# Attention scores of head groups 2 and 3 of block 0: from row strips in the kept projections to stacks loaded from DRAM scratch, with every engine's order written anew

## The chip, the cores and the metric

One Trainium2 chip, all 8 cores. Each core runs the same program on one sequence of the batch of 8, and the cores don't talk to each other. The metric is the device time of the slowest core in microseconds (us). Three runs of the kernel before took 376.48, 376.96 and 377.06 us; the median is 376.96 us.

## The reference

One layer on `x` (8, 1024, 512) and a context of the same shape, all in fp32:

```python
x = x + attention(layernorm(x), ctx, ctx)     # 16 heads of 32, window of 128 keys to either side
x = x + ffn(layernorm(x))                     # 16 experts of 128, the 4 best of a token count
# attention
q = Q @ Wq + bq;  k = K @ Wk + bk;  v = V @ Wv + bv
scores = einsum('bhqd,bhkd->bhqk', q, k) / sqrt(32)
scores = where(|key - query| <= 128, scores, -1e9);  probs = softmax(scores)
out = einsum('bhqk,bhkd->bhqd', probs, v) @ Wo + bo
# ffn: relu(x @ keys[e]) @ values[e], weighted by the gate of expert e, summed over experts
```

## The kernel before

**Numbers.** Every fp32 operand is split into a high and a low part in the fp32r format, and each product is three matmuls: high by high, high by low, low by high (`PRODUCTS`).

**Blocks, groups, units.** A core's 1024 tokens are two blocks of 512 queries; a block is four tiles of 128. The 16 heads are four groups of 4. A *stack* `st` is one group of one block (0 to 3 are groups 0 to 3 of block 0, 4 to 7 those of block 1), and a *unit* `u` is one head of one query tile: 16 units a stack, 128 in all. A unit is: scores (TensorE, 384 keys, 256 in the first and last tile) -> mask and maximum (VectorE, L888) -> exp (ScalarE, L769) -> reciprocal (VectorE) -> normalise (GpSimd, L700) -> three transposes on TensorE (`turn`, L1133) -> copy to SBUF (`move`, L537 on ScalarE or L539 on VectorE) -> product with V (`pv`, L1153). Then follow the output projection (L1172), the second layer norm, the router, and for each of two blocks 16 experts: `hidden` (L1210) and `value` (L1242).

**Jobs.** The projections of q and k (12 matmuls of 512 columns for each group and half, L1077), of v (12 for each tile, L1087) and the transposes of normalised x (`tx`, L1065) are jobs. For each but v, ScalarE rounds the bank to the high part (`round`, L753), VectorE subtracts it for the low part (`evac`, L863). Startup jobs run first: four k groups of context half 0 interleaved by weight piece (L1019), the k groups of half 1, `tx` 0 to 3, q groups 0 and 1. The rest (`FILL_JOBS`) are put between the units. Long jobs are issued in three parts of four matmuls.

**Two ways to the scores.** Block 0 is computed from `kq`, which keeps q and k with 32 features of each of the 4 heads of a group on 128 partitions. A head's contraction is 32 rows, so four heads sit in four row strips of the array: `score_rows` (L1119) issues 12 matmuls, 3 products by 4 heads, for 4 units. Block 1 comes from a *stack*: the same q and k, written to DRAM scratch and read back with three copies of a head's 32 features one above the other (high, high, low of q against high, low, high of k), so that one matmul with 96 rows gives a unit's three products (L1100). Two stack buffers lie over `kq`, which must be free by then.

**Stores and loads, all on the queue of SP.** The k groups of half 1 go to `k_stage` (2 slots), which lies where the single `q_stage` will be. `store` (L617 to L623): for half 0 an edge of 128 keys to scratch; for half 1 an edge to `kq` (L621) and the whole to scratch (L623). A k group can't be rounded before the copy that left its slot has landed. `load_stack` (L637) has six transfers, three of q (256 KB) and three of k (320 KB). Other work of the queue in that stretch: the second half of x (`load_tokens`, L577, which waits for both halves of the low part of Wv), Wo (`load_weight`), bias and scale (`load_rest`), the residual and the experts' weights (L656, L659).

**Order.** Each engine's instructions come from one list: every step has a time in the table `TIMES`, and `all_steps` sorts by it. The times are no waits; they only set in which order an engine issues its steps. `MOVED_BY_ACT` says which unit's move is ScalarE's.

Of the kernel before, what the change touches and what calls it, by code (L numbers as in the profile page):

```python
# [7 lines left out]
F32 = mybir.dt.float32  # L8
# [5 lines left out]
P = 128  # L14
# [12 lines left out]
ROW_UNITS = GROUPS * GROUP  # L27
# [29 lines left out]
FILL_JOBS = (("v", 0), ("v", 1), ("v", 2), ("v", 3), ("v", 4),  # L57
             ("q", 2, 0), ("q", 3, 0), ("tx", 4), ("tx", 6), ("tx", 5), ("tx", 7), ("q", 0, 1), ("q", 1, 1), ("v", 5),
# [3 lines left out]
SCORES_ON_THREE = 84  # L62
# [7 lines left out]
        "job": (52, 753, 1166, 1441, 1510, 1578, 1647, 1716, 1807, 1899, 1991, 2082, 2174, 2268, 2312, 2355, 2447,  # L70
# [4 lines left out]
        "c_hi": (298, 763, 933, 989, 1116, 1188, 1260, 1725),  # L75
        "c_lo": (497, 829, 1034, 1099, 1182, 1254, 1443, 1790),
        "round": (1536, 1599, 1667, 1977, 2034, 2286, 2343, 2391, 2810, 2867, 2914, 3291, 3387, 3656, 6228, 7226,
        7535, 7760, 8004, 8234, 8809, 9654, 11675, 12505),
        "evac": (1885, 1951, 2017, 2083, 2149, 2520, 2632, 2737, 2882, 2948, 3008, 3364, 3459, 3821, 4013, 4814, 5177,
        5814, 6240, 6300, 7299, 7598, 7823, 8080, 8311, 8890, 9726, 10196, 10670, 11074, 11886, 12587),  # L80
        "store": (1963, 2029, 2095, 2161, 2227, 2598, 2960, 3442, 8969, 9804, 11964, 12665),
        "load_weight": (9016, 9851),
        "weight": (370, 710, 880, 1317, 1882, 2091, 3101, 3196, 11072, 11780),
        "weight_lo": (436, 776, 946, 1382, 1991, 3067, 3209, 3526, 11764, 11952),
        "load_rest": (12011,),
        "load_tokens": (3657, 3704),
        "ln_stats": (1509, 1610, 2318, 2419, 4277, 5076, 5446, 5548),
        "ln_rstd": (1622, 1723, 2431, 2532, 4487, 6084, 6138, 6833),
        "ln_apply": (1711, 2215, 2586, 2692, 6122, 6565, 6611, 7244),
        "sel_split": (2274,),  # L90
        "score": (3641, 3992, 4401, 4783, 5214, 5783, 6279, 6617, 6983, 7361, 7781, 8276, 8854, 9276, 9773, 10226,
# [5 lines left out]
        "mask": (3718, 3752, 3786, 3887, 4086, 4134, 4181, 4229, 4494, 4609, 4657, 4705, 4877, 4925, 4980, 5028, 5290,  # L97
# [7 lines left out]
        "exp": (3763, 3813, 3863, 3932, 4144, 4205, 4266, 4327, 4553, 4668, 4837, 4897, 4958, 5019, 5080, 5370, 5430,  # L105
# [7 lines left out]
        "invert": (3921, 4073, 4412, 4419, 4753, 4972, 5718, 5725, 6019, 6184, 6367, 6758, 6766, 6903, 7365, 7373,  # L113
# [4 lines left out]
        "norm": (3941, 3986, 4092, 4137, 4431, 4541, 4597, 4653, 4772, 4828, 4992, 5048, 5737, 5793, 5849, 5905, 6039,  # L118
# [7 lines left out]
        "turn": (4076, 4098, 4485, 4506, 4714, 4747, 4867, 4900, 5280, 5312, 5714, 5747, 5867, 5900, 6210, 6243, 6363,  # L126
# [7 lines left out]
        "move": (4378, 4427, 4542, 4576, 4767, 4799, 5141, 5178, 5332, 5365, 5767, 5800, 5973, 6027, 6286, 6323, 6656,  # L134
# [73 lines left out]
        "logits": (15164, 26995),  # L208
        "logits_evac": (15367, 27197),
        "logits_turn": (15554, 27522),  # L210
        "logits_sum": (15602, 27863),
        "router_exp": (15807, 27895),
        "route": (15868, 16068, 16252, 27888, 28112, 28358),
}
# [1065 lines left out]
```

## Time and profile before

| | |
|---|---|
| median of three runs | 376.96 us |
| the profiled execution's own time | 375.25 us |
| its span (first to last instruction of the slowest core) | 373.5 us |
| spans of the eight cores | 372.1 to 373.5 us |
| granted clock of TensorE | 0.999 to 1.0 on every core |
| TensorE matmuls | 366.3 us busy, 2182 instructions |
| VectorE, ScalarE, GpSimd busy | 279.4, 193.2, 181.8 us |
| DMA | 42.69 MB |

The profile is of one execution. Its own time is 1.7 us under the median of the three runs, and 1.75 us of it lie outside the span. A matmul's record runs from its start to a modelled end and overlaps the next one's, so what a group of matmuls costs the engine is read from the start of one group to the start of the next.

### The profile page before, as it was taken

The page shows a single profiled execution, that of the slowest core. Times are in us where ns is not written, and L with a number is a line of the kernel's source. Part 1 is how long each engine was busy: PE and PEld are TensorE (multiplying, and loading weights), DVE is VectorE, ACT ScalarE, POOL GpSimd, SP SyncE. Part 2 cuts the span into 40 slices and gives each one's busy share as a digit, 9 for nine tenths or more (in the row PEclk, how much of TensorE's full clock was granted, in tenths as well). Part 3 has the DMA queues.
Part 4 walks back from the last instruction along what each step waited for, and adds up shares of the span by engine and source line. Part 5 has one row for each costly group of instructions (what it writes and reads, how often), then busy time and mean ns, then how long its engine had stood idle before and what let it go on. Part 6 is the DMA issues. An engine that isn't in the chain of part 4 may idle for free.

```text
span 373.5 us, 6957 instructions; the slowest of 8 cores (372.1 to 373.5 us)
## 1 busy us (share of the span) xinstructions
PE 366.3 (98%) x2182; PEld 290.2 (78%) x2182; DVE 279.4 (75%) x733; ACT 193.2 (52%) x482; POOL 181.8 (49%) x230
## 2 busy tenths in 40 slices
PE   8999999999999999999999999999999999999995
PEld 5787777668687887678887886888878888888884
DVE  1796899988779998888878776556878666566566
ACT  3655575999768867767456463112233223133220
POOL 2342245555424785737466556352553643455250
PEclk9999999999999999999999999999999999999999
DMA  8994600001897792922223324131332524442303
GB/s 203 296 327 162 170 2 3 1 2 36 197 238 169 218 234 78 207 73 84 85 58 88 84 78 149 36 106 29 84 88 83 141 87 111 114 109 61 135 34 112
DMA packets 23956, 42.69 MB, mean 114 GB/s; under 512 B 2800, under 2 KB 5104, under 8 KB 23920
## 3 DMA queue, kind: packets, MB, share of 16 engines
q1 hardware_dynamic: 23056, 40.68, 39.7%
q10 hardware_dynamic: 864, 1.57, 1.1%
q8 instruction: 18, 0.29, 0.3%
q14 instruction: 18, 0.15, 0.1%
HBM read 34.90 MB, written 6.82 MB: 112 GB/s over the span
## 4 chain that ended last, share of the span: by engine, by line
PE 85%; DMA 5%; DVE 3%; ACT 2%; issue 1%; SPq 1%; POOL 1%; DVEq 0%; ACTq 0%; POOLq 0%
PE bank L1210 23%; PE bank L1242 23%; PE bank L1133 9%; PE bank L1087 6%; PE bank L1077 5%; PE bank L1172 5%; PE bank L1153 4%; PE bank L1119 3%; PE bank L1100 2%; DMA x<-x_dram 2%; DMA k_raw<-L_xattn_Wk_dram 2%; PE bank L1019 1%; DMA k_scratch<-k_stage 1%; PE bank L1190 1%; PE bank L1182 1%
## 5 line engine op out<-in xcount | busy, mean ns | idle before, releaser
L700 POOL TENSOR_SCALAR probs<-probs,row_inv 128x384 f32<-128x384 f32 (+1 forms) x128 | 71.8, 578 | 65.8 <-DVE row_inv L897 65.7
L996 DVE SCALAR_TENSOR_TENSOR x<-bank,gates,x 128x512 f32<-128x512 f32 x127 | 89.4, 744 | 15.1 <-PE bank L1242 14.6
L769 ACT ACTIVATE probs<-neg_scores,neg_max 128x384 f32<-128x384 f32 (+1 forms) x128 | 74.6, 587 | 9.7 <-DVE neg_max L888 7.6
L718 POOL TENSOR_TENSOR values_lo<-raw_expert,values_hi 128x512 fp32r<-128x512 f32 x32 | 41.6, 1299 | 60.2 <-ACT values_hi L807 60.2
L888 DVE CUSTOM_DVE_ANT_0 neg_scores<-bank,window 128x384 f32<-128x384 f32 (+1 forms) x128 | 62.9, 518 | 8.0 <-PE bank L1100 4.5
L815 ACT ACTIVATE active_hi<-bank 128x512 fp32r<-128x512 f32 x32 | 19.1, 596 | 69.5 <-PE bank L1210 65.0
L1210 PE MATMUL bank<-x_t_hi,keys_hi 128*128 128x512 f32 x128 | 50.6, 396 | 0.0
L718 POOL TENSOR_TENSOR keys_lo<-raw_expert,keys_hi 128x512 fp32r<-128x512 f32 x32 | 41.4, 1294 | 19.0 <-ACT keys_hi L807 19.0
L1133 PE MATMUL bank<-ident,probs 128*128 128x128 f32 x352 | 50.5, 276 | 0.0
L1242 PE MATMUL bank<-values_hi,active_hi 128*128 128x512 f32 x127 | 50.2, 396 | 0.0
L1210 PE MATMUL bank<-x_t_hi,keys_lo 128*128 128x512 f32 x128 | 49.9, 390 | 0.0
L1210 PE MATMUL bank<-x_t_lo,keys_hi 128*128 128x512 f32 x128 | 49.9, 390 | 0.0
L1242 PE MATMUL bank<-values_hi,active_lo 128*128 128x512 f32 x127 | 49.5, 390 | 0.0
L1242 PE MATMUL bank<-values_lo,active_hi 128*128 128x512 f32 x127 | 49.5, 390 | 0.0
L1133 PEld LDWEIGHTS bank<-ident,probs 128*128 128x128 f32 x352 | 40.6, 141 | 9.6 <-issue 2.9
L974 DVE SCALAR_TENSOR_TENSOR active_lo<-bank,active_hi 128x512 fp32r<-128x512 f32 x32 | 22.1, 689 | 33.8 <-ACT active_hi L815 33.7
L537 ACT COPY probs_t<-bank 128x384 f32<-128x384 f32 (+1 forms) x69 | 30.4, 455 | 28.5 <-PE bank L1133 28.3
L539 DVE COPY probs_t<-bank 128x384 f32<-128x384 f32 (+1 forms) x59 | 29.8, 513 | 4.4 <-PE bank L1133 3.4
L807 ACT CAST values_hi<-raw_expert 128x512 fp32r<-128x512 f32 x32 | 19.8, 619 | 16.8 <-PE bank L1242 16.8
L1210 PEld LDWEIGHTS bank<-x_t_hi,keys_lo 128*128 128x128 f32 x128 | 24.0, 188 | 5.2
L1242 PEld LDWEIGHTS bank<-values_hi,active_lo 128*128 128x128 f32 x127 | 23.8, 188 | 5.1
L1242 PEld LDWEIGHTS bank<-values_hi,active_hi 128*128 128x128 f32 x127 | 23.9, 188 | 5.0 <-issue 0.4
(132 smaller groups left out, 627.3 us busy)
## 6 DMA issues: line engine op xcount, KB each, us to landing
raw_expert<-L_ffn_keys_dram SPq DMA_DIRECT2D x32, 256.0 KB, 2.8
raw_expert<-L_ffn_values_dram SPq DMA_DIRECT2D x32, 256.0 KB, 2.7
stack_k<-k_scratch SPq DMA_DIRECT2D x12, 320.0 KB, 8.5
stack_q<-q_scratch SPq DMA_DIRECT2D x12, 256.0 KB, 4.7
c_raw<-ctx_dram SPq DMA_DIRECT2D x8, 256.0 KB, 7.0
x_in<-x_dram SPq DMA_DIRECT2D x4, 512.0 KB, 7.7
k_scratch<-k_stage SPq DMA_DIRECT2D x4, 512.0 KB, 4.0
q_scratch<-q_stage SPq DMA_DIRECT2D x4, 512.0 KB, 4.7
```

Source lines behind the costliest of these rows:

```text
L537: eng.copy(dst, src).then_inc(pt_by_act, 1)
L539: eng.tensor_copy(dst, src).then_inc(pt_by_dve, 1)
L700: pool.tensor_scalar(p, p, row_inv[:, u % RING:u % RING + 1], 1.0, ALU.mult, ALU.mult).then_inc(normed, 1)
L718: pool.tensor_tensor(split_w[what][1][:, n % 2, :], raw_expert[number % NRAW][:], split_w[what][0][:, n % 2, :].bitcast(F32), ALU.subtract ...
L769: act.activation(probs[:, u % RING, lo:hi], neg_scores[:, u % NSM, lo:hi], ACT.Exp, bias=neg_max[:, u % RING:u % RING + 1], scale=-1.0, ac ...
L888: dve.tensor_tensor_reduce(out=neg_scores[:, u % NSM, lo:hi], in0=bank[score_ring(u)][:, lo:hi], in1=window[:, lo:hi], scale=-SCALE, scala ...
L974: dve.scalar_tensor_tensor(out=active[1][:, n % 2, :], in0=hidden_bank[:], scalar=0.0, in1=active[0][:, n % 2, :].bitcast(F32), op0=ALU.ma ...
L996: dve.scalar_tensor_tensor(out=x2[blk][:, t, :], in0=bank[value_ring(n * TB + t)][:], scalar=gates[:, blk, t, e:e + 1], in1=x2[blk][:, t, ...
L1087: last = pe.matmul(dst[:], c_t[s][:, t // TB, c, t % TB * P:t % TB * P + P], w["v"][a][:, c, :], start=(m == 0), stop=(m == 3 * C - 1))
L1133: last = pe.transpose(bank[turn_ring(u)][:, col:col + P], probs[:, u % RING, col:col + P], ident[:])
L1210: last = pe.matmul(hidden_bank[:], split_w["keys"][a][:, n % 2, c * P:c * P + P], x2_t[blk][s][:, c, :], start=(c == 0 and m == 0), stop=( ...
L1242: last = pe.matmul(bank[value_ring(number)][:], active[a][:, n % 2, t * P:t * P + P], split_w["values"][v][:, n % 2, :], start=(m == 0), s ...
```

## The change

**Which units.** Only groups 0 and 1 of block 0 keep the strips (8 `score_rows`, before 16); units 32 to 63 get a stacked matmul each. 96 matmuls (24 of them 256 columns wide, the others 384) become 32. Stack buffers are now taken by `(st + 1) % 2`, so stack 2 lies over groups 2 and 3 of `kq` and stack 3 over groups 0 and 1. The four banks of units 0 to 63 are the same as before.

**Transfers.** q of groups 2 and 3 of block 0 goes through `q_stage` to scratch (2 new stores of 512 KB). k of half 0 is stored by `store_first`: an edge for groups 0 and 1 as before, the whole 512 keys for groups 2 and 3 (512 KB in place of 128 KB). The edge from `k_stage` to `kq` is dropped for groups 2 and 3. There are six stack loads, before four: 12 more transfers. Both scratch tensors have rows of 1024 numbers.

**Waits.** Stack 2 waits for the stores of k half 0 (groups 2, 3), of k half 1 and of q of its group; stack 3 also for all 32 strip units; later ones, as before, for the end of the stack two before.

```diff
-ROW_UNITS = GROUPS * GROUP
+ROW_UNITS = 2 * GROUP
-FILL_JOBS = (("v", 0), ("v", 1), ("v", 2), ("v", 3), ("v", 4),
-             ("q", 2, 0), ("q", 3, 0), ("tx", 4), ("tx", 6), ("tx", 5), ("tx", 7), ("q", 0, 1), ("q", 1, 1), ("v", 5),
+FILL_JOBS = (("v", 0), ("v", 1), ("q", 2, 0), ("v", 2), ("v", 3), ("q", 3, 0), ("v", 4),
+             ("tx", 4), ("tx", 6), ("tx", 5), ("tx", 7), ("q", 0, 1), ("q", 1, 1), ("v", 5),
...
+        def staged(q, g, half):
+            return half == 1 or (q == "q" and g >= 2)
...
-                        if half == 0:
-                            sp.dma_start(home[:, :, 0:P], kq[:, g, :, BLK - P:BLK].bitcast(F32)).then_inc(edge_stored, 16)
-                        else:
-                            slot = stage_slot(q, stage_number(*args))
-                            if q == "k":
+                        slot = stage_slot(q, stage_number(*args))
+                        if q == "k" and g < 2:
...
+                        sp.dma_start(home, stage[q][:, slot].bitcast(F32)).then_inc(stored[q][slot], 16)
+                    elif kind == "store_first":
+                        g = args[0]
+                        first = BLK - P if g < 2 else 0
+                        sp.wait_ge(job_free, nth("evac", "k", g, 0))
+                        home = qk_scratch["k"][:, g * P:g * P + P, first:BLK].rearrange("a p n -> p a n")
+                        sp.dma_start(home, kq[:, g, :, first:BLK].bitcast(F32)).then_inc(k0_stored[g], 16)
...
+                        sp.wait_ge(k0_stored[g], 16)
+                        wait_stored(sp, "k", stage_number("k", g, 1))
+                        wait_stored(sp, "q", stage_number("q", g, blk))
+                        if st == 2:
+                            sp.wait_ge(k0_stored[3], 16)
+                        elif st == 3:
+                            for first in range(2):
+                                sp.wait_ge(k0_stored[first], 16)
+                            sp.wait_ge(scores, ROW_UNITS)
+                        else:
+                            sp.wait_ge(scores, (st - 1) * GROUP)
```

**Orders.** All of `TIMES` is new. What the sorted tables give, where they differ most:

```
SP before:  store k00 k10 k20 k30 k01 k11 k21 k31, load_tokens 2 3, store q01, Wo 0, load_stack 4,
            store q11, Wo 1, load_stack 5, keys 0, store q21, load_rest, load_res 0, store q31,
            keys 1, values 0, keys 2, load_stack 6, load_stack 7, values 1, keys 3, values 2
SP after:   store k01 k11, load_tokens 2 3, store k21 k31, store_first 0 1 2 3, store q20, load_stack 2,
            store q30, load_rest, load_stack 3, store q01, Wo 0, Wo 1, load_stack 4, store q11, load_stack 5,
            store q21, load_res 0, store q31, keys 0, keys 1, values 0, keys 2, load_stack 6,
            values 1, keys 3, values 2, load_stack 7
ScalarE before: c_hi 0, Wk 0, Wk 1, c_hi 1, Wk 2, c_hi 2, c_hi 3 ... round k00 k10 k20, c_hi 7, Wq 0, round k30 k01
ScalarE after:  c_hi 0, Wk 0, c_hi 1, Wk 1, c_hi 2, Wk 2, c_hi 3 ... round k00, c_hi 7, round k10 k20 k30 k01, Wq 0
VectorE before: ... evac k01, x apply 1, sel_split, x stats 2 3, evac k11, x apply 2, evac tx0, x apply 3, evac tx1, k21, tx2, tx3
VectorE after:  ... x apply 0 1, evac k01, x stats 2 3, x apply 2 3, evac k11, tx0, tx1, k21, tx2, tx3
TensorE after, from q of group 2 to the first stacked unit: v 2, turn 8 9, strips 16, turn 10 11, v 3 (with strips 20
            and turn 12 13 inside), q group 3, turn 14 15, strips 24, turn 16 17, v 4 (with pv 0 0 to 0 2, strips 28
            and turn 18 to 21 inside), then score 32, turn 22, score 33, turn 23, score 34, score 35
```

(`k01` is k of group 0, half 1; `strips 16` are units 16 to 19.)

## Rows read from the trace of the kernel before

**Rows 1.** The page: busy time (share of the span) xinstructions of each engine.
```profile
PE   366.3 (98%) x2182; PEld 290.2 (78%) x2182; DVE 279.4 (75%) x733; ACT 193.2 (52%) x482; POOL 181.8 (49%) x230
```

**Rows 2.** Busy time by stretch: engines, granted clock, DMA share, GB/s.
```profile
60.00:85.00 25.00, 24.93 (x256) 17.00 (x252) 22.85 (x81) 20.94 (x62) 15.22 (x29) 1.00 0.01 2
```

**Rows 3.** The chain that ended last, in order of time: start, length, what.
```profile
2.09 6.54 DMA k_raw<-L_xattn_Wk_dram
...
9.88 1.30 POOL c_t_lo L424
...
24.36 5.25 DMA k_scratch<-k_stage
...
42.95 2.77 PE bank L1087 x12
```

**Rows 4.** The page's DMA issues: KB each, median us to landing.
```profile
k_scratch<-k_stage SPq DMA_DIRECT2D x4, 512.0 KB, 4.0
```

**Rows 5.** Who TensorE's matmuls waited for.
```profile
PE bank L1065 <- DVE x_in L858: 0.4, 1, 0.4
...
PE bank L1077 <- DVE x_t_lo L877: 0.3, 1, 0.3
```

**Rows 6.** Instructions in order of time, startup: start, length, engine, line, operation.
```profile
15.39 0.69 DVE L834 TENSOR_TENSOR wk_lo<-k_raw,wk_hi 128x512 fp32r<-128x512 f32 x1 [1.33 <-ACT wk_hi L742]
```

**Rows 7.** TensorE in order of time, startup.
```profile
16.39 0.39 PE L1019 MATMUL bank<-c_t_hi,wk_lo 128*128 128x512 f32 x1
```

**Rows 8.** TensorE in order of time, strips of 384 keys between transposes.
```profile
58.69 0.82 PE L1133 MATMUL bank<-ident,probs 128*128 128x128 f32 x6
59.44 0.80 PE L1119 MATMUL bank<-kq 32*128 32x384 f32 x12
...
61.11 0.39 PE L1077 MATMUL bank<-x_t_lo,wq_hi 128*128 128x512 f32 x1
```

**Rows 9.** TensorE in order of time, six transposes between jobs.
```profile
86.85 0.82 PE L1133 MATMUL bank<-ident,probs 128*128 128x128 f32 x6
...
87.74 0.39 PE L1077 MATMUL bank<-x_t_hi,wq_lo 128*128 128x512 f32 x1
```

**Rows 10.** TensorE in order of time, three stacked scores after six transposes.
```profile
112.29 0.82 PE L1133 MATMUL bank<-ident,probs 128*128 128x128 f32 x6
112.87 0.77 PE L1100 MATMUL bank<-stack_k,stack_q 96*128 96x384 f32 x3
...
113.72 0.39 PE L1077 MATMUL bank<-x_t_lo,wq_hi 128*128 128x512 f32 x1
```

**Rows 11.** TensorE in order of time, strips of 256 keys.
```profile
37.74 0.39 PE L1077 MATMUL bank<-x_t_hi,wq_lo 128*128 128x512 f32 x1
38.06 0.62 PE L1119 MATMUL bank<-kq 32*128 32x256 f32 x12
...
38.94 0.39 PE L1087 MATMUL bank<-wv_lo,c_t_hi 128*128 128x512 f32 x1
```

**Rows 12.** TensorE in order of time, three stacked scores of 256 keys.
```profile
124.58 0.52 PE L1100 MATMUL bank<-stack_k,stack_q 96*128 96x256 f32 x3
124.94 0.82 PE L1133 MATMUL bank<-ident,probs 128*128 128x128 f32 x6
```

**Rows 13.** The queue of SP in order of time: q of group 0, then stack 4.
```profile
91.52 0.37 SPq L623 DMA_DIRECT2D q_scratch<-q_stage  x1
...
97.38 1.37 SPq L637 DMA_DIRECT2D stack_k<-k_scratch  x3
```

**Rows 14.** DMA issues of 96 to 100 us: KB each, median us to landing.
```profile
stack_k<-k_scratch SPq DMA_DIRECT2D x3, 320.0 KB, 7.7
```

**Rows 15.** TensorE in order of time: end of q of group 0, first unit of stack 4.
```profile
89.45 0.39 PE L1077 MATMUL bank<-x_t_hi,wq_lo 128*128 128x512 f32 x1
...
108.89 0.77 PE L1100 MATMUL bank<-stack_k,stack_q 96*128 96x384 f32 x3
```

**Rows 16.** The stack_k transfers: time to landing.
```profile
DMA to landing us min/median/max: 6.4/8.5/9.9
```

More of the change, by code:

```diff
@@ L69 @@
 TIMES = {
-        "job": (52, 753, 1166, 1441, 1510, 1578, 1647, 1716, 1807, 1899, 1991, 2082, 2174, 2268, 2312, 2355, 2447,
[4 rows of a table removed]
[L75 to L87, printed above, removed]
@@ new lines @@
+        "c_hi": (298, 620, 800, 952, 1116, 1188, 1260, 1562),
+        "c_lo": (497, 686, 866, 1054, 1182, 1254, 1443, 1676),
+        "round": (1505, 1618, 1675, 1732, 1979, 2254, 2311, 2359, 2694, 2751, 2798, 3180, 3271, 3540, 4935, 6118,
+        7353, 7590, 7841, 8061, 8582, 9422, 11461, 12266),
+        "evac": (1610, 1742, 1808, 1975, 2133, 2578, 2644, 2704, 2766, 2832, 2892, 3252, 3343, 3670, 3897, 4698, 5066,
+        5655, 6069, 6191, 6970, 7425, 7658, 7903, 8126, 8664, 9494, 10059, 10460, 10829, 11573, 12348),
@@ new lines @@
+        "store": (2211, 2656, 3635, 3682, 5144, 6269, 8742, 9573, 11651, 12426),
+        "store_first": (3729, 3776, 3823, 3870),
+        "load_weight": (8789, 8836),
+        "weight": (370, 710, 880, 1317, 2036, 2131, 2990, 3085, 10835, 11618),
+        "weight_lo": (436, 932, 993, 1382, 2145, 2995, 3098, 3410, 11639, 11753),
+        "load_rest": (6316,),
+        "load_tokens": (3541, 3588),
+        "ln_stats": (1509, 1874, 2199, 2300, 4244, 4869, 5453, 5554),
+        "ln_rstd": (1622, 1987, 2379, 2433, 4516, 5495, 6193, 7367),
@@ new lines @@
+        26570, 27291, 27810, 28411, 28975, 29503, 30070, 30615, 31162, 31692, 32256, 32806, 33282, 33830, 34379,
+        34995, 35540, 36018),
+        "value": (16230, 16299, 16464, 16532, 16874, 16942, 17375, 17443, 17608, 17677, 17985, 18054, 18327, 18395,
[8 rows of a table added]
+        "add": (16325, 16394, 16568, 16634, 17139, 17252, 17470, 17538, 17703, 17772, 18089, 18155, 18457, 18523,
[8 rows of a table added]
+        "final": (28225, 28424, 34465, 34843, 36421, 36487, 36553, 36584),
+        "res_bias": (12651, 12777, 13325, 13899, 21931, 23138, 23264, 25366),
@@ L214 @@
+        "out_evac": (12855, 13232, 13731, 14306, 23107, 23608, 24582, 26012),
[6 rows of a table added]
+        "logits": (14925, 27028),
+        "logits_evac": (15128, 27230),
+        "logits_turn": (15346, 27349),
+        "logits_sum": (15400, 27550),
+        "router_exp": (15433, 27583),
+        "route": (15529, 15975, 16159, 27641, 27871, 28055),
 }
@@ L220, in streams @@
     runs = [(n, t) for n in range(RUNS) for t in range(TB)]
-    stored = [job for job in JOBS if job[0] == "k" or job[0] == "q" and job[2]]
+    stored = [job for job in JOBS if job[0] == "k" and job[2] or job[0] == "q" and (job[2] or job[1] >= 2)]
     def of(kind, names):
@@ L238, in streams @@
         "round": of("round", [job for job in JOBS if job[0] != "v"]), "evac": of("evac", JOBS), "store": of("store", stored),
+        "store_first": of("store_first", range(GROUPS)),
         "load_weight": of("load_weight", HALVES[8:]), "weight": of("weight", HALVES), "weight_lo": of("weight_lo", HALVES),
@@ L246, in streams @@
         "norm": of("norm", units), "turn": of("turn", units), "move": of("move", units),
-        "load_stack": of("load_stack", range(GROUPS, STACKS)),
+        "load_stack": of("load_stack", range(2, STACKS)),
         "pv": of("pv", [(st, k) for st in range(STACKS) for k in PV_TILES[st // GROUPS]]),
@@ L273, in build_kernel @@
     weight_in = {"q": wq, "k": wk, "v": wv, "o": wo}
-    qk_scratch = {q: nc.dram_tensor(f"{q}_scratch", (2, D, n), F32, kind="Internal").ap() for q, n in (("q", BLK), ("k", KEYS))}
+    qk_scratch = {q: nc.dram_tensor(f"{q}_scratch", (2, D, SEQ), F32, kind="Internal").ap() for q in "qk"}
     items = all_steps()
@@ L374, in build_kernel @@
         stage = {"k": k_stage, "q": q_stage}
-        edge_stored = sem("edge_stored")
+        k0_stored = [sem(f"k0_stored{g}") for g in range(GROUPS)]
         stored = {"k": [sem(f"k_stored{i}") for i in range(NKSTAGE)], "q": [sem(f"q_stored{i}") for i in range(NQSTAGE)]}
@@ L455, in job_bank, with all_staged @@
             return bank[job_ring(nth("job", *job) - 1)]
+        def staged(q, g, half):
+            return half == 1 or (q == "q" and g >= 2)
+        def all_staged(q):
+            return [it[1:] for it in items if it[0] == "store" and it[1] == q and staged(*it[1:])]
         def stage_number(q, g, half):
-            mine = [it for it in items if it[0] == "store" and it[1] == q and it[3] == 1]
-            return mine.index(("store", q, g, half))
+            return all_staged(q).index((q, g, half))
         def split_home(q, g, half, part):
-            if half == 0:
+            if not staged(q, g, half):
                 first = KEYS if q == "q" else 0
@@ L472, in wait_stored @@
         def wait_stored(eng, q, number):
-            copies = 2 if q == "k" else 1
-            eng.wait_ge(stored[q][stage_slot(q, number)], 16 * copies * (number // len(stored[q]) + 1))
+            slot = stage_slot(q, number)
+            leaving = [2 if job[0] == "k" and job[1] < 2 else 1 for job in all_staged(q)[slot:number + 1:len(stored[q])]]
+            eng.wait_ge(stored[q][slot], 16 * sum(leaving))
         def unit(u):
@@ L614, in _ @@
                         sp.wait_ge(job_free, nth("evac", *args))
[L615 to L624 removed]
+                        home = qk_scratch[q][:, g * P:g * P + P, half * BLK:half * BLK + BLK].rearrange("a p n -> p a n")
+                        slot = stage_slot(q, stage_number(*args))
+                        if q == "k" and g < 2:
+                            sp.dma_start(kq[:, g, :, BLK:KEYS].bitcast(F32), stage[q][:, slot, :, 0:P].bitcast(F32)).then_inc(stored[q][slot], 16)
+                        sp.dma_start(home, stage[q][:, slot].bitcast(F32)).then_inc(stored[q][slot], 16)
[5 more added lines that the diff above has]
+                        sp.dma_start(home, kq[:, g, :, first:BLK].bitcast(F32)).then_inc(k0_stored[g], 16)
                     elif kind == "load_stack":
@@ L627, in _ @@
                         blk, g = divmod(st, GROUPS)
-                        for q in "qk":
-                            wait_stored(sp, q, stage_number(q, g, 1))
-                        sp.wait_ge(edge_stored, 16 * GROUPS)
-                        sp.wait_ge(scores, (st - 1) * GROUP if st > GROUPS + 1 else (st - GROUPS + 1) * GROUP * 2)
+                        sp.wait_ge(k0_stored[g], 16)
[9 more added lines that the diff above has]
+                            sp.wait_ge(scores, (st - 1) * GROUP)
                         for q, parts_of in (("q", (0, 0, 1)), ("k", (0, 1, 0))):
+                            first, count = (blk * BLK, BLK) if q == "q" else (first_key(blk), KEYS)
                             for r, part in enumerate(parts_of):
-                                src = qk_scratch[q][part, g * P:g * P + P, :]
-                                sp.dma_start(stack[st % 2][q][DK * r:DK * r + DK].bitcast(F32),
-                                             src.rearrange("(h p) n -> p h n", p=DK)).then_inc(got_stack[st % 2], 16)
+                                src = qk_scratch[q][part, g * P:g * P + P, first:first + count]
+                                sp.dma_start(stack[(st + 1) % 2][q][DK * r:DK * r + DK].bitcast(F32),
+                                             src.rearrange("(h p) n -> p h n", p=DK)).then_inc(got_stack[(st + 1) % 2], 16)
                     elif kind == "load_res":
@@ L746, in _ @@
                             act.wait_ge(got_bias[q], 16)
-                        if half and stage_number(*args) >= len(stored[q]):
+                        if staged(*args) and stage_number(*args) >= len(stored[q]):
                             wait_stored(act, q, stage_number(*args) - len(stored[q]))
-                        elif half and q == "q":
+                        elif staged(*args) and q == "q":
                             for last in range(GROUPS - NKSTAGE, GROUPS):
@@ L1095, in _ @@
                         if u % GROUP == 0:
-                            pe.wait_ge(got_stack[st % 2], 16 * 6 * ((st - GROUPS) // 2 + 1))
+                            pe.wait_ge(got_stack[(st + 1) % 2], 16 * 6 * (st // 2))
                         if earlier_user(u, score_ring) is not None:
                             pe.wait_ge(masked, earlier_user(u, score_ring) + 1)
-                        col = (tile - 1) * P - first_key(1)
-                        pe.matmul(bank[score_ring(u)][:, lo:hi], stack[st % 2]["q"][0:3 * DK, h, t * P:t * P + P],
-                                  stack[st % 2]["k"][0:3 * DK, h, col + lo:col + hi],
+                        col = (tile - 1) * P - first_key(st // GROUPS)
+                        pe.matmul(bank[score_ring(u)][:, lo:hi], stack[(st + 1) % 2]["q"][0:3 * DK, h, t * P:t * P + P],
+                                  stack[(st + 1) % 2]["k"][0:3 * DK, h, col + lo:col + hi],
                                   start=True, stop=True).then_inc(scores, 1)
```

75 lines of the change are left out of this document (28 added, 47 removed), and 187 rows, old and new, of the table TIMES.

## The prediction

> **What bounds the kernel now.** I read the page first. TensorE's matmuls are busy 366.3 of 373.5 us, the next engine, VectorE, 279.4 [rows 1]. So the time falls only if TensorE's own work gets shorter or one of its waits goes. The view by stretch says the same of the part that is changed: from 60 to 85 us TensorE is busy 24.93 of 25.00 us at full granted clock, VectorE 22.85, and the DMA engines are all but idle, 0.01 [rows 2]. That last number matters for the new transfers. The view of waits shows few for TensorE, five in all, and those after the warm-up lie in the first 33 us [rows 5]. The chain in order of time tells what lies behind them [rows 3]: a piece of Wk that lands at 8.63, the low part of a context piece on GpSimd behind it, later the 5.25 us in which a k group leaves its stage, and after that VectorE's subtractions for x, for which q of group 0 waits (`x_t_lo` in [rows 5]). From 38 to 369 us TensorE runs without a gap, so what it wins early it should keep.
>
> **Term 1, the startup order.** Three things are moved.
>
> (a) The cast of context piece 1 no longer stands behind that of Wk piece 1, which had to wait until 8.63 [rows 3]. GpSimd's 1.30 us then starts earlier, and TensorE's second round of products ends about 0.9 us sooner. But the fourth piece of Wk is late whatever the order: its low part is made at 15.39 and takes 0.69, so it is there at 16.08, and its first user starts at 16.39 [rows 6, 7]. Hence no more than 0.3 us of the 0.9 gets through.
>
> (b) VectorE normalises tiles 2 and 3 of x before it evacuates k of group 1. TensorE's wait of 0.4 us for that [rows 5] goes.
>
> (c) SP issues the store of k of group 0, half 1, first and not behind the four edge stores. It left at 24.36 and took 5.25 us with those stores beside it [rows 3]; the median of the four stores of that kind is 4.0 [rows 4]. Leaving at 24.4 as before and taking 3.5 to 4.0, it lands at about 28, some 1.4 us sooner. Its waiter (round of k group 2) and, behind it on ScalarE and VectorE, x's tiles 2 and 3 come sooner by as much, and the last wait, 0.3 us by its row [rows 5] and 0.4 by the matmuls' starts, goes.
>
> Together 0.3 + 0.4 + 0.4 = **1.1 us**. What is late next is TensorE's own arrival, within some 0.3 us of the x_t subtraction (31.3 against 31.0 by the sum of VectorE's durations), so I keep 0.6 to 1.3 as bounds. What is paid: the stores of k groups 2 and 3 now stand on SP behind the loads of x, which wait for Wv's low part, until about 38 us. Their waiters are the round of q of group 2 (q_stage lies over k_stage) and stack 2, both over 10 us later; cost nothing, and if the stores came over 12 us late, q of group 2 would hold its bank and TensorE behind it.
>
> **Term 2, strips to stacks.** A matmul of 512 columns takes a slot of 0.23 us (twelve in 2.77) [rows 3]. A strip group of 384 keys: from the first transpose at 58.69 to where a normal slot would begin, 61.11 less 0.23, are 2.19 us for six transposes, the group and six more [rows 8]. Six transposes between jobs cost 87.74 - 0.23 - 86.85 = 0.66 [rows 9]. The group thus costs 2.19 - 1.32 = 0.87. Three stacked units behind six transposes: 113.72 - 0.23 - 112.29 = 1.20, less 0.66, is 0.54, so four cost 0.72 [rows 10]. Saved: 0.15. Six of the eight groups are of this width. For 256 keys the strips cost 38.94 - 0.23 - 37.97 (the slot after 37.74) = 0.74 [rows 11], three stacked units 0.36 [rows 12], four 0.48. Saved: 0.26, twice. The sum is 6 x 0.15 + 2 x 0.26 = **1.4 us**. Bounds: nothing, if stacked units set singly between jobs of another shape lose it; 2.4 us (0.3 a group), if the smaller pieces also let transposes and moves meet better.
>
> The rows thus give 0.87 for 12 matmuls in strips and 0.72 for 4 in stacks. The Trainium skill, "TensorE: Matmul & The Clock Gate", Part 3 (Measured speedup), has 3.07 times for four row tiles of K=32, N=512; by it 12 strips would cost 3.9 matmuls, stacks cost 4, and term 2 would be nil. It speaks against the change, and the trace lies 0.15 a group to the other side of it.
>
> **Transfers.** Two stores of 512 KB for q, 768 KB more for k, two stack loads of 1.7 MB, in a stretch where the DMA engines are idle [rows 2]. No engine's compute is added; SP has queue time. The question is only whether a stack lands before its first unit. For stack 4: last matmul of q at 89.45, store at 91.52, last k transfer issued by 98.75 and landed about 7.7 later, at 106.4, used at 108.89 [rows 13 to 15]: 17 us needed. For stack 2 TensorE has between q of group 2 and unit 32: 12 parts of four matmuls (11.0 us at 0.92), 38 transposes (3.6 us at 0.095, from [rows 9] and its six) and four strip groups (3.3), 18 us without the three V products among them, about 21 with them. Slack 4 us. Stack 3 waits for the strips' end, 10.4 us before it can be there (2.7 of issue, 7.7 of landing), and has 16 units of work before it, near 18 us. Stack 4 keeps its distance of some 19 us, but with both halves of Wo ahead of its loads: 512 KB more before it and none behind, slack 1 to 2. Stack 7 goes behind three loads of expert weights, but more products stand between its load and unit 112 than between stack 4's and unit 64. I cost all at nothing. `load_rest`, the residual and the bank rings change nothing on TensorE's path.
>
> **Term 3, other new orders.** Moves, masks and norms stand otherwise from 40 us on. TensorE has no listed wait there, and VectorE, at 91% [rows 2], has little room to pay. I take nothing, with 0.7 either way.
>
> **Sum.** 375.25 - 1.1 - 1.4 = 372.75 us on the profiled execution's own time, which lies 1.71 under the median of the runs. Against that median: 376.96 - 2.5 = **374.5 us**.
>
> **Rivals.**
>
> *Packing is worth its price.* Strips cost as much as stacks once the orders around them change, and only the startup gains: 376.96 - 1.1 = 375.9. Against it: the two costs come from the same neighbours, transposes and jobs [rows 8, 10]. The 3.07 times of the Trainium skill's Part 3 would give this case too. 0.14.
>
> *The cover is gone.* From 60 to 85 us VectorE is at 91%. TensorE comes earlier to transposes whose probabilities aren't ready, and term 1 is given back there: 376.96 - 1.4 = 375.6. For it: 2.1 us of slack in 25. Against: the wait list, with none of TensorE's in that stretch. 0.08.
>
> *Nothing is left.* Both terms lost to new waits of the same size, or the fourth Wk piece and x bound the start anyway while strips cost no more: 377.0. 0.07.
>
> *A stack is late, and it is slower.* Stack 2 becomes a chain: q, round, evac, store, six loads, unit 32. All of TensorE's work stands behind that unit's wait. It decides when the chain takes over 21 us; with a store of 5.25 us [rows 3] and the longest landing, 9.9 [rows 16], it is 2.1 + 5.25 + 2.7 + 9.9 = 20. To eat the 2.5 us and end slower by 0.2% it has to take over 24. At 25.5: 376.96 - 2.5 + 4.5 = 379.0. For it: it is a new chain with one stage slot. Against: idle DMA engines. 0.09.
>
> The forecast has 0.62.
>
> **Range and chances.** About 0.2% (0.75 us) is what a measurement of this kernel can tell from no change. The forecast's own range is 373.3 to 375.8 (terms at their bounds, not all at once). The range reaches up over the first three rivals: 373.2 to 377.0. Faster: 0.62 and most of the first two rivals, 0.76. Same: 0.15. Slower: 0.09.
>
> **What would show it.** Right: TensorE starts q of group 0 at about 31.3 (32.41 before), 64 matmuls fewer, 96 in strips (192 before), units 32 to 63 at 0.12 to 0.18 us each, no wait for a stack load, the end of the last value matmul 2 to 3 us earlier. Wrong: the first unit of stack 2 or 4 waiting for a stack_k transfer; TensorE waiting for probs or probs_t between 40 and 110; q of group 0 still waiting for x_t_lo.

## The result, and the profile after

The changed kernel takes **379.99 us** (median of 6 runs, 379.08 to 382.02), the kernel before 376.97 (6 runs, 376.46 to 377.06). The ratio is 1.0088, with a 95% interval of 1.0069 to 1.0107: slower, where 374.5 was predicted, with a range of 373.2 to 377.0. On the chips of the first eight experiments most executions, of the kernel before too, had cores at a granted clock of 0.92, so there the median span of the cores at 0.985 or more is compared with that of the kernel before on the same chip, and medians of whole runs leave out executions with such cores.

The page of the changed kernel (the profiled execution took 379.08 us), its first lines and its DMA issues:

```profile
span 377.3 us, 6845 instructions; the slowest of 8 cores (374.6 to 377.3 us)
...
PE 368.8 (98%) x2118; PEld 295.2 (78%) x2118; DVE 277.1 (73%) x733; ACT 193.7 (51%) x482; POOL 179.6 (48%) x230
...
PEclk9989999999998999999999999999999999999999
...
stack_k<-k_scratch SPq DMA_DIRECT2D x18, 320.0 KB, 10.4
stack_q<-q_scratch SPq DMA_DIRECT2D x18, 256.0 KB, 6.0
q_scratch<-q_stage SPq DMA_DIRECT2D x6, 512.0 KB, 5.8
...
k_scratch<-k_stage SPq DMA_DIRECT2D x4, 512.0 KB, 6.9
```

The 64 matmuls are gone (2182 to 2118), and yet TensorE is busy for 2.5 us longer than in [rows 1]. All four kinds of scratch transfer are slower: a piece of `stack_k` takes 10.4 us where it took 8.5 [rows 16], a k store 6.9 for 4.0 [rows 4]. The page is that of the slowest core; over the eight cores the median of `stack_k` is 8.4 to 10.7 us, before 7.4 to 8.8. The two 8s in the clock row, at 19 to 28 and at 113 to 123 us, say where TensorE stayed busy on the same work for longer.

What TensorE's matmuls waited for, against [rows 5]:

```profile
PE bank L1119 <- DMA stack_k<-k_scratch: 3.3, 2, 2.9
PE bank L1055 <- DVE k_stage L847: 1.4, 1, 1.4
```

The waits for x of [rows 5] are gone. In their place stands one for a stack (L1119 is the stacked score, formerly L1100). All eight cores have it, with 2.1 to 3.6 us in total; the prediction had named this wait as a sign that it was wrong. The longest, 2.9 us, is stack 4's. The chain of waits from 85 to 125 us, in order of time (start, length, what):

```profile
90.71 5.96 DMA q_scratch<-q_stage
96.81 0.33 SPq L656
...
98.60 1.35 SPq L656
99.95 0.05 issue
100.00 11.17 DMA stack_k<-k_scratch
111.18 0.04 issue
111.22 0.79 PE bank L1119 x3
112.01 4.34 PE bank L1106 x12
```

A landing is counted from the start of its own issue. So the kernel before has to be read in the same way: its first load of the stack, its last one, and the landing of that last one.

```profile
96.06 1.28 SPq L637 DMA_DIRECT2D stack_q<-q_scratch  x3
...
98.33 0.43 SPq L637 DMA_DIRECT2D stack_k<-k_scratch  x1
...
stack_k<-k_scratch SPq DMA_DIRECT2D x1, 320.0 KB, 8.8
```

From the store to the first load of the stack are 6.1 us (before 96.06 - 91.52 = 4.5), from there to the start of the last load 3.2 (before 98.33 - 96.06 = 2.3), and the last landing takes 11.2 (before 8.8). That is 20.5 us for 15.6. Between the store's issue and its arrival at unit 64 TensorE has 17.6 us of other work (its wait begins at 111.22 - 2.87 = 108.35, less 90.71), about as before (108.89 - 91.52 = 17.4, [rows 13, 15]). The rest, 20.5 - 17.6 = 2.9 us, is the wait. TensorE in order of time shows it, and what comes behind it:

```profile
107.53 0.82 PE L1152 MATMUL bank<-ident,probs 128*128 128x128 f32 x6
111.22 0.79 PE L1119 MATMUL bank<-stack_k,stack_q 96*128 96x384 f32 x3 [2.87 <-DMA stack_k<-k_scratch]
111.85 0.39 PE L1106 MATMUL bank<-wv_hi,c_t_hi 128*128 128x512 f32 x1
112.08 0.40 PE L1106 MATMUL bank<-wv_lo,c_t_hi 128*128 128x512 f32 x1
...
113.70 0.63 PE L1106 MATMUL bank<-wv_hi,c_t_hi 128*128 128x512 f32 x1
114.12 0.63 PE L1106 MATMUL bank<-wv_lo,c_t_hi 128*128 128x512 f32 x1
```

Busy time by stretch (PE, PEld, DVE, ACT, POOL, then granted clock, DMA share, GB/s):

```profile
108.00:110.00 2.00, 0.35 (x4) 0.11 (x2) 1.24 (x3) 0.93 (x4) 2.00 (x5) 1.00 1.01 235
110.00:112.00 2.00, 0.78 (x4) 0.78 (x5) 0.19 (x1) 0.00 (x0) 0.99 (x2) 1.00 0.55 196
112.00:114.00 2.00, 2.00 (x8) 1.58 (x7) 1.80 (x7) 1.31 (x4) 0.00 (x0) 0.67 0.02 6
114.00:116.00 2.00, 2.00 (x6) 1.54 (x6) 0.00 (x0) 0.00 (x0) 0.00 (x0) 0.50 0.72 207
116.00:118.00 2.00, 2.00 (x14) 1.79 (x13) 1.62 (x6) 1.62 (x3) 0.30 (x1) 0.98 0.88 191
```

After the idle time the granted clock falls to 0.50, its lower level, for some 3.5 us: a slot of 512 columns lasts 0.43 us in place of 0.23, seven times, and the slots at either end are stretched by less. The twelve matmuls of this job take 116.18 - 111.85 = 4.3 us in place of 2.8, so the lower clock costs about **1.6 us**. So the wait is paid for more than half again.

Stack 2, the new chain, is late by less: 0.4 us on this core, and 0.6 to 1.3 us on four others. TensorE in order of time at unit 32, and the chain's piece before it:

```profile
72.60 0.39 PE L1119 MATMUL bank<-stack_k,stack_q 96*128 96x256 f32 x1 [0.39 <-DMA stack_k<-k_scratch]
```
```profile
60.26 12.29 DMA stack_k<-k_scratch
```

The last piece took 12.29 us to land, beside the stack's other five loads and, from 65.17 on, one store of q and two loads of 256 and 0.5 KB. The DMA engines had been idle until the change brought its own transfers; these alone are late here.

The startup, by stretch, in the kernel after (first two) and before (last two):

```profile
16.00:20.00 4.00, 4.00 (x17) 3.31 (x16) 3.39 (x8) 2.99 (x5) 0.56 (x1) 0.81 1.00 343
20.00:24.00 4.00, 4.00 (x17) 3.33 (x16) 3.93 (x9) 2.26 (x3) 1.11 (x2) 0.81 0.94 317
```
```profile
16.00:20.00 4.00, 4.00 (x19) 3.31 (x18) 3.61 (x10) 2.49 (x4) 1.35 (x2) 1.00 0.84 257
20.00:24.00 4.00, 4.00 (x19) 3.32 (x18) 4.00 (x8) 3.16 (x4) 2.42 (x1) 1.00 1.01 325
```

From about 15 to 27 us the granted clock of this core is 0.81, and a slot 0.26 us for 0.23, some 1.6 us in all. All eight cores of this execution have such a stretch, six of them of 11 us or more and cores 4 and 5 of some 5 us. The first strips start at 37.83, hardly sooner than at 38.06 in [rows 11]. The account of the two spans, 373.5 and 377.3 us: startup -0.2 (its gain less the 1.6), stack 2 +0.4, stack 4 +2.9, the clock behind it +1.6, the cheaper scores by the prediction -1.4. That makes +3.3 of the 3.8.

### The profile page after: what moved, and what is told of

It reads as the page before. It is cut to its first block, busy times and chain, and to the rows that moved or that the text cites. A ratio compares the mean times of both kernels' runs of the same rounds, so it can differ in the third digit from the quotient of the medians.

```text
span 377.3 us, 6845 instructions; the slowest of 8 cores (374.6 to 377.3 us)
## 1 busy us (share of the span) xinstructions
PE 368.8 (98%) x2118; PEld 295.2 (78%) x2118; DVE 277.1 (73%) x733; ACT 193.7 (51%) x482; POOL 179.6 (48%) x230
## 4 chain that ended last, share of the span: by engine, by line
PE 83%; DMA 9%; DVE 3%; issue 2%; SPq 1%; ACT 1%; DVEq 0%; ACTq 0%
PE bank L1229 23%; PE bank L1261 22%; PE bank L1152 8%; PE bank L1096 7%; DMA stack_k<-k_scratch 6%; PE bank L1191 6%; PE bank L1172 4%; PE bank L1119 4%; PE bank L1038 3%; DMA q_scratch<-q_stage 3%; PE bank L1106 2%; SPq L656 1%; PE bank L1055 1%; PE bank L1084 1%; PE bank L1209 1%
## 5 line engine op out<-in xcount | busy, mean ns | idle before, releaser
L719 POOL TENSOR_SCALAR probs<-probs,row_inv 128x384 f32<-128x384 f32 (+1 forms) x128 | 70.4, 565 | 75.7 <-DVE row_inv L916 75.6
L788 ACT ACTIVATE probs<-neg_scores,neg_max 128x384 f32<-128x384 f32 (+1 forms) x128 | 74.6, 587 | 16.8 <-DVE neg_max L907 14.3
L907 DVE CUSTOM_DVE_ANT_0 neg_scores<-bank,window 128x384 f32<-128x384 f32 (+1 forms) x128 | 63.0, 517 | 11.2 <-PE bank L1119 7.2
L826 ACT CAST values_hi<-raw_expert 128x512 fp32r<-128x512 f32 x32 | 19.8, 619 | 24.7 <-PE bank L1261 24.7
L1119 PE MATMUL bank<-stack_k,stack_q 96*128 96x384 f32 (+1 forms) x96 | 28.0, 363 | 3.3 <-DMA stack_k<-k_scratch 3.3
L826 ACT CAST keys_hi<-raw_expert 128x512 fp32r<-128x512 f32 x32 | 19.8, 618 | 18.9 <-PE bank L1229 16.9
## 6 DMA issues: line engine op xcount, KB each, us to landing
stack_k<-k_scratch SPq DMA_DIRECT2D x18, 320.0 KB, 10.4
```

What stands on the lines that cost most here:

```text
L719: pool.tensor_scalar(p, p, row_inv[:, u % RING:u % RING + 1], 1.0, ALU.mult, ALU.mult).then_inc(normed, 1)
L788: act.activation(probs[:, u % RING, lo:hi], neg_scores[:, u % NSM, lo:hi], ACT.Exp, bias=neg_max[:, u % RING:u % RING + 1], scale=-1.0, ac ...
L826: act.copy(split_w[what][0][:, n % 2, :], raw_expert[number % NRAW][:]).then_inc(split_hi, 1)
L907: dve.tensor_tensor_reduce(out=neg_scores[:, u % NSM, lo:hi], in0=bank[score_ring(u)][:, lo:hi], in1=window[:, lo:hi], scale=-SCALE, scala ...
L1119: pe.matmul(bank[score_ring(u)][:, lo:hi], stack[(st + 1) % 2]["q"][0:3 * DK, h, t * P:t * P + P], stack[(st + 1) % 2]["k"][0:3 * DK, h, c ...
```

## The experiments

Two questions were open. Does the startup's dip in clock come from the new order of the casts, and why are the stacks late: the second half of Wo ahead of stack 4's loads, or the loads themselves?

**First casts put back**, in the changed kernel.

```diff
-        "c_hi": (298, 620, 800, 952, 1116, 1188, 1260, 1562),
-        "c_lo": (497, 686, 866, 1054, 1182, 1254, 1443, 1676),
+        "c_hi": (298, 763, 933, 989, 1116, 1188, 1260, 1562),
+        "c_lo": (497, 829, 1034, 1099, 1182, 1254, 1443, 1676),
-        "weight_lo": (436, 932, 993, 1382, 2145, 2995, 3098, 3410, 11639, 11753),
+        "weight_lo": (436, 776, 946, 1382, 2145, 2995, 3098, 3410, 11639, 11753),
```

> The changed kernel with the kernel before's order of the first casts (context pieces 1 to 3 again behind the pieces of Wk). Theory A (TensorE without its pause at 9 us is what lowers the granted clock from 14 to 27 us): the clock in that stretch is 1.00 again, the first strip starts at about 37.0 instead of 37.8, and the time falls by 0.8 to 1.5 us against the changed kernel, to about 1.006 of the kernel before. Rival B (the clock fell for something later in the startup, the order of layer norm, evacuations and stores): the clock stays at 0.81 and the time is the changed kernel's or 0.2 us more.

Measured: the median core took 376.1 us (22 cores), 2.5 over the kernel before on that chip (373.6, 38 cores). Cores 6 and 7 had full clock in the startup, waited 3.6 and 2.7 us for `stack_k`, and fell in clock behind it. So putting the casts back doesn't mend the kernel.

**Wo behind stack 4's loads.**

```diff
-        "load_weight": (8789, 8836),
+        "load_weight": (9100, 9600),
```

> The changed kernel with the two loads of Wo behind the loads of stack 4 (store q of group 0, stack 4, Wo 0, store q of group 1, Wo 1). Theory C (the 1 MB of Wo in front delays the store of q and stack 4): unit 64 waits under 0.5 us instead of 2.9, the clock doesn't fall to half at 112 us, and the time falls by 3 to 4.5 us against the changed kernel. Rival D (the loads of a stack are themselves slower now, from scratch rows of 4 KB, or the chain from the end of q to unit 64 is too short anyway): the wait stays over 1.5 us and the gain is under 2 us.

Measured: 373.6 us (14 cores), as the kernel before. It is 2.5 less than the run above, which differs from it by the casts too. All profiled cores had a granted clock of 0.92, at which TensorE arrives later, so that their missing wait proves little.

**Both edits.**

> Both edits together. Under A and C: 373.5 to 375 us where the kernel before has 377, faster than both kernels by 0.5% or more. Under B and D: still 379 to 380. Under C alone 376 to 377, under A alone 378.5.

Measured: 373.1 us (22 cores), 3.0 less than with the old casts alone (376.05 less 373.1), and that is the worth of Wo's place here. Core 0 took 370.4 us, with full clock and no wait for a stack. Core 1 took 377.0: it waited 1.4 us for two stacks, 1.7 for `x_in` and once, at 130 us, 1.8 for a transpose's copy.

**The kernel before with the new first casts**, the first edit's values the other way round.

> The kernel before with the changed kernel's order of the first casts and nothing else. Theory A: the granted clock falls to about 0.81 somewhere between 12 and 28 us, and the time is 0.5 to 1.7 us above the kernel before. Rival B: the clock stays at 1.00 and the time is the same or up to 0.3 us less.

Measured: full clock in the startup on the six cores at full clock, and 373.3 us (24 cores) against 373.6. By stretch, core 2:

```profile
16.00:20.00 4.00, 4.00 (x19) 3.29 (x19) 3.81 (x10) 2.96 (x5) 1.35 (x2) 1.00 0.98 344
20.00:24.00 4.00, 4.00 (x20) 3.29 (x19) 3.97 (x9) 2.83 (x4) 2.42 (x1) 1.00 1.01 336
```

The theory that the casts' order makes the clock fall is refuted here.

**The changed kernel again**, without an edit, on another chip.

> The changed kernel as it is, once more, on the chip of the next three. Theory A (the new order of the first casts brings the lower clock of the startup): the granted clock falls to 0.81 between 14 and 28 us here too, and the time is again 1.007 to 1.011 of the kernel before. Rival B2 (the fall belongs to the chip or the moment, not to the kernel): the clock of the startup is 1.00 on this chip, and the time is 1.5 us lower, 1.003 to 1.006.

Measured: 375.8 us (32 cores) against 373.1 of the kernel before (28 cores). Cores 2, 3, 6 and 7 waited 3.0 to 4.9 us for `stack_k`. Core 2's waits, and its clock by stretch:

```profile
PE bank L1119 <- DMA stack_k<-k_scratch: 3.2, 1, 3.2
PE bank L1055 <- DVE k_stage L847: 1.4, 1, 1.4
PE bank L1096 <- DVE x_t_lo L896: 1.0, 1, 1.0
```
```profile
16.00:20.00 4.00, 4.00 (x19) 3.30 (x18) 3.44 (x8) 2.94 (x5) 0.56 (x1) 1.00 0.98 334
...
112.00:118.00 6.00, 6.00 (x22) 4.85 (x21) 2.49 (x9) 2.26 (x5) 0.00 (x0) 0.61 0.49 106
```

On these four cores the same program has full clock in the startup, and it is still 2.7 us slower than the kernel before. The startup's dip is not needed for the loss; the wait for stack 4 and the clock behind it come back.

**Wo late, and both edits, on this chip.**

> The kernel of e2_wo_late once more, since most cores of that run had a granted clock of 0.92 for its whole length. Theory C: no wait over 0.5 us before unit 64, no fall of the clock at 112, 3 to 4.5 us less than the changed kernel on the same chip. Rival D: under 2 us less.

> The kernel of e3_both once more. Theory A: 0.8 to 1.5 us below e6_wo_late_again, by the startup's clock, and 373.5 to 375 us in all. Rival B2: within 0.4 us of e6_wo_late_again, either way, both 1 to 3 us faster than the kernel before.

Measured: 372.6 us (18 cores) and 373.1 (42 cores). With Wo late two of four cores at full clock still waited 2.1 and 2.3 us for `stack_k`, with both edits four of four 0.6 to 2.2. One core of each run also waited at unit 32 for normalised probabilities, 0.7 and 1.3 us. Moving Wo brings the kernel back to about the time of before, but the stacks still come late: something else makes the loads slow.

**Scratch rows padded.** Both scratch tensors of the changed kernel have rows of 1024 numbers, 4096 bytes from one to the next. Before, k had 640 numbers (2560 bytes) and q 512 (2048 bytes). Nothing else in this edit differs from the changed kernel:

```diff
-    ... nc.dram_tensor(f"{q}_scratch", (2, D, SEQ), F32, kind="Internal").ap() for q in "qk"}
+    ... nc.dram_tensor(f"{q}_scratch", (2, D, SEQ + 2 * P), F32, kind="Internal").ap() for q in "qk"}
```

> The changed kernel with scratch rows of 1280 numbers in place of 1024, so that a row's pitch is 5120 bytes and not 4096. Theory D (rows at a pitch of 4 KB make the stack loads slower): the stack_k transfers' median falls from 10.4 to 8.5 us or less, unit 64 waits under 1.5 us, and the time falls by 1.5 to 4 us. Rival (the pitch doesn't matter): median 9.8 to 10.8, same wait, same time within 0.5 us.

Measured: 371.1 us (26 cores), against 375.8 for the changed kernel without the edit and 373.1 for the kernel before, all on one chip. Of the six profiled cores outside the 0.92, five had no wait for a stack, and one waited 1.3.

The last four ran together, and of them whole runs are compared (kernel before: 376.54 us, 15 runs).

**The kernel before with rows 4096 bytes apart**, and nothing else changed.

```diff
-    ... nc.dram_tensor(f"{q}_scratch", (2, D, n), F32, kind="Internal").ap() for q, n in ...
+    ... nc.dram_tensor(f"{q}_scratch", (2, D, SEQ), F32, kind="Internal").ap()[:, :, 0:n] for q, n in ...
```

> The kernel before with its scratch rows at a pitch of 4096 bytes (1024 numbers, of which it uses 512 or 640), nothing else. Theory P (the pitch is what slows the stores to scratch and the stack loads): the median landing of stack_k rises from 8.5 to about 10 us, q_scratch's from 4.7 to about 5.8, and unit 64 begins to wait on some cores; spans of cores at full clock rise by 0 to 2 us. Rival (the loads were slow because of what ran beside them in the changed kernel): medians and spans as in the kernel before.

Measured: 380.33 us (6 runs), ratio 1.0117 (1.0079 to 1.0155). The page, and the waits of TensorE:

```profile
span 378.6 us, 6957 instructions; the slowest of 8 cores (372.8 to 378.6 us)
...
stack_k<-k_scratch SPq DMA_DIRECT2D x12, 320.0 KB, 9.9
stack_q<-q_scratch SPq DMA_DIRECT2D x12, 256.0 KB, 6.3
```
```profile
PE bank L1100 <- DMA stack_k<-k_scratch: 2.5, 1, 2.5
```

This one line, in the kernel that has no such wait, brings the wait and its price: landing 9.9 us for 8.5 [rows 16] (over the eight cores 8.4 to 10.6, before 7.4 to 8.8), six of eight cores waiting 1.0 to 3.0 us at stack 4, and three of them with a lower clock behind it. Core 3 waited 3.0 us and had this stretch:

```profile
112.00:118.00 6.00, 6.00 (x25) 4.96 (x25) 4.23 (x14) 2.48 (x6) 2.47 (x5) 0.72 0.52 124
```

**The padded kernel, whole runs.**

> The kernel of e8_padded once more, for its time. Theory P: cores at full clock have spans with a median of about 371.1 us where the kernel before has 373.1, and an undisturbed run is 0.4 to 0.7% faster than the kernel before. Rival (the first look was a lucky one): spans within 0.7 us of the kernel before's.

Measured: 374.69 us (12 runs), ratio 0.9955 (0.9932 to 0.9979). Its page and its waits:

```profile
span 373.6 us, 6845 instructions; the slowest of 8 cores (370.4 to 373.6 us)
...
stack_k<-k_scratch SPq DMA_DIRECT2D x18, 320.0 KB, 8.4
```
```profile
PE bank L1084 <- DVE x_in L877: 1.7, 2, 1.4
PE bank L1055 <- DVE k_stage L847: 1.4, 1, 1.4
PE bank L1038 <- ACT wk_hi L761: 0.4, 1, 0.4
```

None of the eight cores waits for a stack, and the clock behind unit 64 stays full. What remains on the slowest core lies in the startup. The queue of SP and TensorE at stack 4:

```profile
91.76 0.38 SPq L629 DMA_DIRECT2D q_scratch<-q_stage  x1
...
98.32 1.82 SPq L656 DMA_DIRECT2D stack_k<-k_scratch  x3
```
```profile
109.17 0.77 PE L1119 MATMUL bank<-stack_k,stack_q 96*128 96x384 f32 x3
```

The last of these three loads was issued at 99.72 and landed 8.7 us later, at 108.4: the stack is there 0.7 us before its unit, with both halves of Wo still ahead of it. That is thin, which the next run tests.

**Padded, and Wo late.**

> Padded rows and the loads of Wo behind stack 4 together. If the wait at unit 64 was all that either edit removes, this is within 0.5 us of e10_padded_again. If stack 4 is still late on some cores with the padding alone, this one is 0.5 to 1.5 us lower in its slowest cores.

Measured: 374.23 us (6 runs), ratio 0.9936 (0.9915 to 0.9956), no wait for a stack on any core. It is the fastest version, though the interval overlaps that of the run above: once the loads are quick enough, Wo's place is worth nothing that these runs can tell in time.

**A smaller pad**, rows of `SEQ + 32`, 4224 bytes apart.

> The changed kernel with rows of 1056 numbers, a pitch of 4224 bytes. If it is the exact 4 KB pitch that hurts, this is like e10_padded_again (stack_k median near 8.3 us, spans near 371). If a small offset isn't enough, it lies between the changed kernel (375.8) and that.

Measured: 374.85 us (5 runs), ratio 0.9949 (0.993 to 0.9967). `stack_k` lands in 7.5 us on the slowest core and in 7.5 to 9.3 over the eight, where rows of 5120 bytes gave 7.8 to 8.9. Two cores still waited for stack 4, 0.9 and 0.5 us. The slowest core lost 2.7 us to late pieces of Wk. Thus 128 bytes undo nearly all of it, and what hurts is the distance of exactly 4096 bytes, not a wide one; the tensors of this run are only 3% larger than those of the changed kernel.

**Stack 4 in all of them.** From the issue of the store of q to the last landing, with its first part, and the landing of the last load alone (us, medians of the profiled execution's eight cores, lowest and highest in brackets):

| | row distance, bytes | halves of Wo ahead | store to last landing | store to first load | last landing |
|---|---|---|---|---|---|
| kernel before | 2560 and 2048 | 1 | 15.3 (14.5 to 16.3) | 4.0 | 8.7 |
| the same, rows wide | 4096 | 1 | 19.0 (16.9 to 20.5) | 5.4 | 11.3 |
| changed kernel | 4096 | 2 | 19.8 (19.3 to 20.5) | 5.3 | 11.9 |
| padded | 5120 | 2 | 16.4 (15.3 to 16.8) | 4.1 | 9.4 |
| padded, Wo late | 5120 | 0 | 15.0 (14.4 to 15.7) | 3.9 | 8.9 |
| smaller pad | 4224 | 2 | 16.8 (15.5 to 18.6) | 4.0 | 10.4 |

The distance alone brings 3.8 us in the kernel before and 3.4 in the changed one, part of it on the store's side and more on the loads' side. Both halves of Wo ahead are worth 1.4.

## Why the prediction was wrong

**The step that failed** is "I cost all at nothing" under **Transfers**. It took the price of a stack load from [rows 14, 16], from tensors whose rows lie 2560 and 2048 bytes apart, and put it on tensors whose rows lie 4096 apart. The changed row length stood in the change's description and was given no cost. For stack 4 the step allowed "slack 1 to 2"; from the store on the transfers took 20.5 us where the kernel before took 15.6. The step's own sum was also short: it took the median landing of the three k loads, 7.7, for the last one's, which was 8.8 from 98.33. So the stack landed at 107.1 and not at 106.4, and the kernel before had 1.8 us to spare and not 2.5. The row distance costs this chain 3.4 to 3.8 us. The kernel before with this row distance alone, slower by 1.17%, and the changed kernel without it, faster by 0.45%, show the cause from both sides. The Trainium skill, "DMA: Bandwidth & Descriptors", section Latency and other measured facts, states that copies between HBM tensors ran at 164 GB/s with rows 2 MiB apart and at 103 with rows 4 MiB apart, and that on the latter a pad of 4 KiB brought 214 where one of 192 B brought 97. The direction agrees. Here the loss shows already at 4 KiB, and a pad of 128 bytes takes back most of it, by the 19.8 and 16.8 us of the table.

**Wo ahead of stack 4's loads** was named as half of that thin slack, and it did count: with the slow loads, moving it was worth 3.0 and 3.1 us (376.05 to 373.1 with the old casts, 375.75 to 372.65 without). With quick loads it takes 1.4 us off the chain, but the time doesn't measurably change, as the stack is there before its unit either way.

**The rival "a stack is late, and it is slower"** was the right one. It had 0.09, named stack 2, which cost 0.4 us here and up to 1.3 on other cores, and had idle DMA engines as the argument against it, though stack 2's last piece took 12.29 us in that very stretch. Its worst case had 5.25 + 2.7 + 9.9 = 17.9 us from the store on; the chain took 72.55 - 53.98 = 18.6. With padded rows no core waited for stack 2. Its price also left out the clock: 1.6 us behind a wait of 2.9.

**Terms 1 and 2** were to bring 2.5 us together. With the row distance mended, and nothing else touched, the whole runs show 376.54 - 374.69 = 1.85 us, and the median core 373.6 - 371.35 = 2.25. The start of the first strips divides the two terms. From there to the end of the span the eight cores of the kernel before took 335.2 to 336.0 us (median 335.4), those of the padded kernel 334.0 to 334.2 (334.1). So 1.3 us are gained behind that point, where 1.4 were forecast for term 2 and nothing for term 3.

Term 1 is the rest, 0.55 to 0.95 us, where 1.1 were forecast with 0.6 as the lower bound. By the start of the first strips it is less: 37.4 in the median core before (36.8 to 38.1) and 37.1 in that of the padded kernel (36.2 to 39.4). The prediction had read core 7, with 38.06 in [rows 11]. Of the kernel before, cores 0, 2, 4 and 6 started q of group 0 at 31.3 to 31.5 already, which is where term 1 was to bring core 7. As for the parts: the new first casts alone gave 373.3 for 373.6, no more than a hint at (a)'s 0.3. (b) was to end the wait for `x_in`. It is gone on most cores, but on five cores of four versions it is 1.7 us, and in both runs with rows of 5120 bytes whose eight cores had full clock these are the slowest cores. (c) holds in part: the wait for `x_t_lo` was 0.3 to 1.0 us on seven cores with rows of 4096 bytes, and at most 0.2 with padded rows.

For term 2, four stacked units in the changed kernel last from 103.25 to 104.03:

```profile
103.25 0.94 PE L1119 MATMUL bank<-stack_k,stack_q 96*128 96x384 f32 x4
104.03 0.82 PE L1152 MATMUL bank<-ident,probs 128*128 128x128 f32 x6
```

That is 0.78 us for the 0.72 expected, beside 0.87 for a strip group. On that row a wide group saves 0.09, and term 2 would be 6 x 0.09 + 2 x 0.26 = 1.1 us and not 1.4; the 1.3 measured behind the strips' start lie between. The 3.07 times of the Trainium skill, "TensorE: Matmul & The Clock Gate", Part 3, would have made term 2 nil; the trace stays on the other side of it, by less than before. The rivals of strips that cost the same and of a cover gone are not borne out: the padded kernel gained 1.3 us behind the strips' start, and none of its cores waited for probabilities. With slow loads and Wo late two cores did, 0.7 and 1.3 us at unit 32.

**Term 3**, nothing, holds too: in the padded kernel no wait of TensorE stands behind 40 us on the slowest core.

In the sum for stack 2, 38 transposes at 0.095 give 3.6 us; by the 0.66 for six of [rows 9] they are 4.2. The slack of 4 us would have been larger by that, so it is not what made the stack late.

**Open:** what made the startup clock 0.81 in one execution, when the same program had 1.00 on four cores of another chip. A granted clock of 0.81 in these stretches is also what the cores with 0.92 over the whole show, in the kernel before with the new casts too (its cores 6 and 7 from 16 to 24 us), which speaks for the chip at that moment and against the program as the cause; this isn't shown. Open too is why a distance of 4096 bytes is slow (store and load were not padded apart), and why equal waits were followed by a lower clock on some cores only.

## What to carry to other kernels

When a change widens or merges a scratch tensor, its row distance is a change of its own: price its transfers anew, and pad rows that come to lie exactly 4096 bytes apart. A landing time is the price of a transfer in its layout, and DMA engines that are idle before the change say nothing about it. A chain ends with its last landing, so take that one and not the median. Where a chain of store and load has a slack of 1 to 2 us, a late landing costs the wait and, on some cores, the lower clock behind it. And read more cores than the slowest: a gain in the startup that the slowest core shows may be what half of the cores have already.

## What the hardware showed unexpectedly

With rows 4096 bytes apart the chain of stack 4, from the store of q to the last landing, took 19.0 and 19.8 us in the median core, with 5120 bytes 16.4 and with 4224 bytes 16.8; with 2560 and 2048 bytes, and one half of Wo ahead in place of two, it took 15.3.

After a wait for stack 4 of 2.0 us or more TensorE's granted clock fell on some cores (0.77 after 2.0 us, 0.72 after 2.9 and 3.0, 0.50 after 4.9, over 112 to 118 us) and stayed at 1.00 on others, with waits of 2.1 and even 3.0. The same came in the startup on two cores of padded versions: after waits of 1.95 and 1.97 us for a piece of Wk the granted clock was 0.50, its lower level, for two to three us.

And the clock was 0.81 for 11 us or more of dense startup work on six cores of one execution, and for some 5 us on the other two.
